# Two attention stages of a transformer block: rotation sums moved to the vector engine, low halves moved to GpSimd, two transfers reordered, task tables rearranged

## The chip, the cores and the metric

The kernel runs on one core of a Trainium2 chip. The metric is the device time of one execution in microseconds (us). The engines are TensorE (PE: matmuls, with PEld its weight loads), VectorE (DVE), ScalarE (ACT), GpSimd (POOL) and SyncE (SP), which here only issues DMAs. Each engine works through its own instructions in order; engines wait for each other on semaphores.

## What is computed

The input x is 8 batches of 512 tokens of 128 features. Four layers follow one another, each adding to x; the two layers that this change touches are the attentions.

```python
# first attention ("a"): 16 query heads, 4 key/value heads of 64, rotated, causal
x1, x2 = x[..., ::2], x[..., 1::2]
rotated = concatenate([x1 * cos - x2 * sin, x1 * sin + x2 * cos], axis=-1)   # of q and of k
att = softmax(where(mask, q @ k.T / sqrt(64), -inf));  y = att @ v;  x = x + y @ Wo
# then a mixture of 8 experts, 2 per token
# second attention ("b"): 16 query, key and value heads, no rotation, no mask
scores = q @ k.T / 8;  x = x + softmax(scores) @ v @ W_out
# then the mixture of experts again
```

## The kernel before

Numbers are kept as a high and a low half in 16 bits, so that three or so 16-bit matmuls stand for one of 32 bits. Of an exponential the high half `ph` is the 16-bit value, and the low half `pl` is `pf - ph`, the 32-bit value less the high half (`low_half`, L542). The matmul with the values (`pe_mix`) needs both.

**Steps and units.** Each attention works in 32 steps: 8 batches, 4 groups of 4 query heads. A step has 16 units: head `h` (0 to 3) and key chunk `kc` (0 to 3, 128 keys each). In the causal attention a unit is 512, 384, 256 or 128 columns wide for `kc` = 0 to 3; in the other one always 512. A unit goes: scores on PE (`S`, into PSUM tile `st`, two buffers) three units ahead, exponential on ACT (`E`, written once in 32 bits and once in 16), low half on DVE or POOL (`R`), then the mix on PE (`X`).

**Work for later steps beside it.** While a step's units run, PE also makes the projections of the step after next (`P0`.. into PSUM tile `pj`), the values of the next (`V`), and the "maxes" of the next: `m00` to `m33` are scores of head h, query tile q into the two buffers of `mx`; DVE reduces each to its maximum (L598). `m` number k waits until DVE has taken number k-2. `M0` and `M1` turn the maxima of heads 0 and 1, and 2 and 3, into rows (PE L267); ACT copies them (`N0`, `N1`, L432), and SP sends them to the tile `turned` (L722, `turned<-rows`), where the scores of head 0 or head 2 need them. `Y` turns finished heads, `W` is the output projection (once per batch, L330), `D` the division by the sum of a head, `LX`/`XL` the normalisation of the next batch, `WA` and `ST` add the output and take statistics.

**Rotation.** A projection arrives in `pj` plain and with its halves swapped. DVE multiplies the one by cosines into `rope1` and the other by sines into `rope2`, both in SBUF (`dve_rope`, tasks `C`), which frees `pj`. POOL adds the two into `qr` (`pool_rope_sum`, tasks `S` of the POOL table, L660), ACT takes the high half of it (`H`, L423), POOL the low half (`L`, L667). There are 3 such items a step: one of keys on 64 partitions, two of queries on 128. SP then sends the halves to `turned` (queries) and `kt` (keys). The second attention has no rotation: ACT and DVE take the halves straight from `pj` (L426, L577).

**What sets the order.** Each engine's table is a string: tasks of slot 0, a bar, tasks of slot 1, and so on for 16 slots; the engine runs them in exactly that order in every step. In `Attention(...)` the last argument, `low_on_dve`, names the chunks whose low halves DVE takes ((2,) in the first attention: every unit of 256 columns), and the one before, `cast_on_dve`, the chunks whose 16-bit copy DVE makes ((1, 3) in the second). The order of the DMAs is that of `sp_step`. Once a step SP also issues `zero_piece`, 516 KB of clearing of a buffer in HBM that the experts use later; nothing in the attention waits for it.

Of the kernel before, what the change touches and what calls it, by code (L numbers as in the profile page):

```python
# [101 lines left out]
def first_attention():  # L102

    pe = ("V0 S X|S M1 X m00 TX|S X m01|m02 S P0 Y0 X m03|S X m10 Y1 P1|m11 S m12 X|S X m13|S P2 X|M0 S X|"
          "W0 S W1 W2 m20 X W3|S m21 m22 P3 X|S X m23|P4 S X|S X m30|S m31 X|m32 S X m33")
    act = "U0 E|N1 E|E K0|E|E K1 H0|E|E|E|E N0|E|E|H1 E|E|XH E|E|E H2"
    dve = ("Z0 D m00 R|XK R m01|m02 R C0 m03|m10 R|D R m11|C1 R|m12 R m13 C2|R|D m20 R|WA m21 R|m22 C3 ST R LX|"
           "C4 m23 R m30 m31|D R m32|R|m33 R XL|R")
    pool = "L2 R|R|R|S0 R|R|L0 R|R S1|R|R|R|R|R L1|R S2|R|R|R"
    return Attention("a", True, True, 1, 5, 1, pe, act, dve, pool, ("L2",), (), (2,))  # L110


def second_attention():

    pe = ("S m00 X|V0 m01 S M1 X|S X|m02 S m03 V1 TX X|S m10 X Y0 m11|P0 m12 S X|S X m13 Y1|P1 S m20 X|"
          "S X M0 W0|W1 W2 S X W3 m21|S m22 X|m23 S X|m30 S X|P2 S X|S m31 X|P3 m32 S m33 X")
    act = "E U0|E|E N1|U1 E|E K0 H0|E|E K1|H1 E|E N0|E|E|E|E H2|E|E|H3 XH E"
    dve = ("D m00 R m01|Z0 m02 R m03|XK R|R Z1 m10|D R m11|L0 R|m12 R|R m13 L1 m20|D R|R|m21 m22 R WA|ST LX R|"
           "D R|m23 R L2|m30 m31 R m32|L3 m33 XL R")
    pool = "|".join(["R"] * UNITS)  # L120
    return Attention("b", False, False, GROUP, 4, 2, pe, act, dve, pool, (), (1, 3), ())
# [292 lines left out]
def act_split_high(act, m, a, s, x, before, i):  # L414
# [1240 lines left out]
```

## Time and profile before

| | |
|---|---|
| time, median of 3 runs | 2232.12 us (2230.18 to 2235.56) |
| the profiled execution | 2238.05 us, its span 2236.2 us |
| busy share of the span | PE 78%, DVE 78%, POOL 65%, ACT 59% |

The span by fortieths (55.9 us each), with the busy tenths of each engine and the granted TensorE clock in tenths:

```profile
PE   0889989989999811993699999989999999811993
DVE  5788798897988576777697978797869787576676
POOL 1787787787877556563276767676767676656563
PEclk9999999999999955997799999999999999955997
```

The first attention fills the second to the fourteenth slice, the second one the twentieth to the thirty-fourth; between and behind them lie the experts. A 9 in the PE row does not mean that matmuls are issued without pause, since the durations of matmuls overlap each other and bridge short waits.

### The profile page before, as it was taken

To read this page: it belongs to the slowest core of one execution; us is meant where nothing else is said; L and a number is where in the kernel's file an instruction comes from. 1 tells how busy PE (TensorE), PEld (TensorE's weight loads), DVE (VectorE), ACT (ScalarE), POOL (GpSimd) and SP (SyncE) were. 2 spreads that over 40 slices of the span, in tenths; PEclk is the share of its full clock that TensorE was granted. 3 is DMA by queue.
4 is the path that set the end of the run, shared out by engine and by line. 5 is a ranking of instruction groups with operands and counts; after the bars stand their busy time and mean duration, and the time that the engine had idled before them with its cause. 6 is when DMAs were issued, how large, how long until landed. Compare 5 with 4: busy or idle time off the path is not lost.

```text
span 2236.2 us, 59321 instructions
## 1 busy us (share of the span) xinstructions
PE 1750.5 (78%) x20896; PEld 1219.0 (55%) x20897; DVE 1733.4 (78%) x3967; ACT 1329.6 (59%) x2917; POOL 1452.7 (65%) x1408
## 2 busy tenths in 40 slices
PE   0889989989999811993699999989999999811993
PEld 0466666666666611772256565656565656511773
DVE  5788798897988576777697978797869787576676
ACT  3576676676766610873476767676757676510773
POOL 1787787787877556563276767676767676656563
PEclk9999999999999955997799999999999999955997
DMA  5332223232323122234333333333333332122225
GB/s 214 86 80 60 73 67 78 61 80 60 80 62 76 39 81 80 75 80 110 83 85 77 83 79 89 78 84 80 79 77 79 80 81 76 35 81 80 72 80 141
DMA packets 238976, 181.11 MB, mean 81 GB/s; under 512 B 24848, under 2 KB 231952, under 8 KB 238224
## 3 DMA queue, kind: packets, MB, share of 16 engines
q1 hardware_dynamic: 229520, 158.93, 27.3%
q0 software_dynamic: 9216, 18.96, 2.6%
q8 instruction: 153, 2.51, 0.5%
q14 instruction: 87, 0.71, 0.1%
HBM read 30.38 MB, written 56.97 MB: 39 GB/s over the span
## 4 chain that ended last, share of the span: by engine, by line
PE 44%; DVE 26%; DMA 8%; SPq 7%; issue 6%; POOL 5%; ACT 3%; DVEq 0%; POOLq 0%; ACTq 0%
DVE maxes L598 6%; PE pj L330 5%; DMA turned<-rows 5%; PE st L284 4%; DVE pl L542 4%; PE mx L249 4%; PE st L285 4%; POOL slots_in L1050 3%; PE pv L1113 3%; PE pj L207 2%; DVE ph L530 2%; PE pv L308 2%; PE pj L209 2%; PE pj L208 2%; PE pv L311 2%
## 5 line engine op out<-in xcount | busy, mean ns | idle before, releaser
L542 POOL TENSOR_TENSOR pl<-pf,ph 128x512 f16<-128x512 f32 x896 | 920.2, 1041 | 427.1 <-ACT ph L402 281.1
L400 ACT ACTIVATE pf<-st 128x512 f32<-128x512 f32 (+3 forms) x1024 | 529.7, 517 | 290.0 <-PE st L288 156.7
L598 DVE TENSOR_REDUCE maxes<-mx 128x1 f16<-128x512 f32 (+3 forms) x1024 | 576.4, 585 | 117.0 <-PE mx L249 59.6
L308 PE MATMUL pv<-vb,ph 128*128 128x66 f16 x3328 | 411.1, 193 | 27.9 <-DVE pl L542 21.8
L311 PE MATMUL pv<-vb,ph 128*128 128x64 f16 x3328 | 410.3, 194 | 0.0
L313 PE MATMUL pv<-vb,pl 128*128 128x66 f16 x3328 | 408.6, 192 | 0.0
L284 PE MATMUL st<-turned,kt 128*128 128x512 f16 (+3 forms) x1024 | 350.8, 343 | 55.0 <-DMA turned<-rows 47.6
L249 PE MATMUL mx<-kt,turned 128*128 128x512 f16 (+3 forms) x1024 | 349.0, 345 | 53.3 <-DVE maxes L598 50.2
L308 PEld LDWEIGHTS pv<-vb,ph 128*128 128x128 f16 x3328 | 313.0, 97 | 123.3 <-DVE pl L542 28.3
L402 ACT ACTIVATE ph<-st 128x512 f16<-128x512 f32 (+3 forms) x768 | 375.8, 489 | 0.0
L285 PE MATMUL st<-turned,kt 65*128 65x512 f16 (+3 forms) x1024 | 351.9, 344 | 0.0
L311 PEld LDWEIGHTS pv<-vb,ph 128*128 128x128 f16 x3328 | 310.7, 97 | 55.3 <-issue 2.4
L313 PEld LDWEIGHTS pv<-vb,pl 128*128 128x128 f16 x3328 | 311.8, 99 | 0.0
L1256 POOL DMA_INDIRECT returned<-y,to x160 | 166.4, 1040 | 130.5 <-DVE y L1220 100.5
L530 DVE CAST ph<-pf 128x512 f16<-128x512 f32 x256 | 181.8, 710 | 61.8 <-ACT pf L400 61.7
L1050 POOL DMA_INDIRECT slots_in<-kt,slot x128 | 126.0, 985 | 103.4 <-DVE slot L958 67.6
L249 PEld LDWEIGHTS mx<-kt,turned 128*128 128x128 f16 x1024 | 100.2, 98 | 139.4 <-DVE maxes L598 99.2
L542 DVE TENSOR_TENSOR pl<-pf,ph 128x256 f16<-128x256 f32 x128 | 154.5, 1207 | 8.7 <-ACT ph L402 7.8
L284 PEld LDWEIGHTS st<-turned,kt 128*128 128x128 f16 x1024 | 99.4, 97 | 113.1 <-issue 62.2
L232 PE MATMUL tr<-ident,xn 128*128 128x128 f16 x256 | 27.2, 270 | 161.8 <-DVE xn L504 160.5
L660 POOL TENSOR_TENSOR rope<-rope 128x512 f32<-128x512 f32 (+1 forms) x96 | 121.8, 1269 | 43.7 <-DVE rope L568 38.3
L667 POOL TENSOR_TENSOR el<-rope,eh 128x512 f16<-128x512 f32 (+1 forms) x96 | 116.4, 1212 | 20.6 <-ACT eh L423 20.6
(193 smaller groups left out, 3971.8 us busy)
## 6 DMA issues: line engine op xcount, KB each, us to landing
slots_in<-nothing SPq DMA_DIRECT2D x68, 516.0 KB, 5.0
turned<-eh SPq DMA_DIRECT2D x256, 128.0 KB, 2.4
kt<-eh SPq DMA_DIRECT2D x320, 64.0 KB, 2.1
turned<-el SPq DMA_DIRECT2D x256, 64.0 KB, 2.1
xb<-slots_in SPq DMA_DIRECT2D x80, 129.0 KB, 2.2
kt<-el SPq DMA_DIRECT2D x160, 64.0 KB, 2.1
kt<-xn SPq DMA_DIRECT2D x32, 256.0 KB
yt<-returned SPq DMA_DIRECT2D x32, 256.0 KB, 4.6
```

The costliest lines, as they stand in the source:

```text
L249: last = pe.matmul(m.mx[:, k % 2, 0:keys], m.qt[par][:, h, qt * P:(qt + 1) * P], m.kt[par][:, 0, hk, 0:keys], start=True, stop=not a.causa ...
L284: pe.matmul(out, m.kt[par][:, 0, hk, keys], m.qt[par][:, h, q0:T], start=True, stop=False, skip_group_check=True)
L285: last = pe.matmul(out, m.kt[par][0:HD + 1, 1, hk, keys], m.tt[par][0:HD + 1, h, q0:T], start=False, stop=not a.causal, skip_group_check=True)
L308: pe.matmul(m.pv[:, h % 2, qt, :], m.ph[:, r, q], v[:, kc, hv, 0:VW], start=first, stop=False, skip_group_check=True)
L311: pe.matmul(m.pv[:, h % 2, qt, 0:HD], m.ph[:, r, q], v[:, kc, hv, VW:VW + HD], start=False, stop=False, skip_group_check=True)
L313: last = pe.matmul(m.pv[:, h % 2, qt, :], m.pl[:, r, q], v[:, kc, hv, 0:VW], start=False, stop=(kc == NT - 1), skip_group_check=True)
L400: last = act.activation(m.pf[:, r, q0:T], m.st[:, u % 2, q0:T], ACT.Exp, scale=HD ** -0.5)
L402: last = act.activation(m.ph[:, r, q0:T], m.st[:, u % 2, q0:T], ACT.Exp, scale=HD ** -0.5)
L530: dve.tensor_copy(m.ph[:, r, q0:T], m.pf[:, r, q0:T]).then_inc(s.cast, 1)
L542: eng.tensor_tensor(m.pl[:, r, q0:T], m.pf[:, r, q0:T], m.ph[:, r, q0:T], ALU.subtract)\
L598: dve.tensor_reduce(m.maxes[:, h // 2, qt, h % 2:h % 2 + 1], m.mx[:, k % 2, 0:(qt + 1) * P if a.causal else T], AX.X, ALU.max).then_inc(s. ...
L1050: pool.indirect_dma_start(out=s.slots_in[:, :], out_offset=bass.IndirectOffsetOnAxis(ap=m.slot[:, r, k, t:t + 1], axis=0), in_=m.send[:, r ...
```

## The change

In the first attention DVE now writes one product back into `pj` itself and adds the other to it from there, so that the sum comes out of PSUM, and `pj` is free only after the sum; POOL's rotation sums are gone. For item 0 `rope1` now takes the sine product, for items 1 and 2 the cosine product as before. All low halves of the exponentials are POOL's (`low_on_dve` is empty). `zero_piece` is issued behind the second rows of maxima in both attentions. In the second attention those rows also go ahead of the last three key transfers of the pair of heads before (head 3's), which are issued at the start of the next step. All tables of both attentions but POOL's in the second are rearranged.

```diff
@@ first_attention, second_attention (a line or two of the tables)
-    act = "U0 E|N1 E|E K0|E|E K1 H0|E|E|E|E N0|E|E|H1 E|E|XH E|E|E H2"
+    act = "E U0|N1 E|E K0|E|E K1 H0|E|E|E|N0 E|E|E|E|H1 E XH|E|E|E H2"
-    act = "E U0|E|E N1|U1 E|E K0 H0|E|E K1|H1 E|E N0|E|E|E|E H2|E|E|H3 XH E"      # second attention
+    act = "E U0 N1|E|E|U1 E|E H0 K0|E|E|H1 K1 E|E|N0 E|E|E|E|H2 E XH|E|H3 E"
-    pool = "L2 R|R|R|S0 R|R|L0 R|R S1|R|R|R|R|R L1|R S2|R|R|R"
-    return Attention("a", True, True, 1, 5, 1, pe, act, dve, pool, ("L2",), (), (2,))
+    pool = "L2 R|R|R|R|R L0|R|R|R|R|R|R|R L1|R|R|R|R"
+    return Attention("a", True, True, 1, 5, 1, pe, act, dve, pool, ("L2",), (), ())
...
@@ -418,7 +418,7 @@
         head = (0, 1, 3)[i] if a.rotary else (1, 1, 3, 3)[i]
         wait(act, s.max_scored, before.count(UNITS, NT * head + 1))
     if a.rotary:
-        wait(act, s.rope_sum, x.count(3, i + 1))
+        wait(act, s.p_free, x.count(a.projections, 2 * i + 1))
         rows = HD if i == 0 else P
         act.activation(m.eh[0:rows, i, :], m.qr[0:rows, (3 * x.g + i) % 2, :], ACT.Copy).then_inc(s.split_high, 1)
     else:
@@ -557,19 +557,24 @@
 def dve_rope(dve, m, a, s, x, i):
-    item = (i + 1) // 2
-    r = (3 * x.g + item) % 2
+
     wait(dve, s.projected, x.count(a.projections, i + 1))
-
-    wait(dve, s.rope_sum, x.count(3, item - 1))
     out = m.pj[:, :]
+    if i % 2:
+        dve.tensor_tensor(m.rope1[:, :], out, m.cos[:, :], ALU.mult).then_inc(s.p_free, 1)
+        return
+    item = i // 2
+    rows = HD if i == 0 else P
     if i == 0:
-        dve.tensor_tensor(m.rope1[0:HD, r, :], out[0:HD, :], m.cos[0:HD, :], ALU.mult)
-        dve.tensor_tensor(m.rope2[0:HD, r, :], out[HD:P, :], m.sin[HD:P, :], ALU.mult).then_inc(s.p_free, 1)
-    elif i % 2:
-        dve.tensor_tensor(m.rope1[:, r, :], out, m.cos[:, :], ALU.mult).then_inc(s.p_free, 1)
+        dve.tensor_tensor(m.rope1[0:HD, :], out[HD:P, :], m.sin[HD:P, :], ALU.mult)
+        dve.tensor_tensor(out[0:HD, :], out[0:HD, :], m.cos[0:HD, :], ALU.mult).then_inc(s.rotated, 1)
     else:
-        dve.tensor_tensor(m.rope2[:, r, :], out, m.sin[:, :], ALU.mult).then_inc(s.p_free, 1)
+        dve.tensor_tensor(out, out, m.sin[:, :], ALU.mult).then_inc(s.rotated, 1)
+    wait(dve, s.rotated, x.count(3, item + 1))
+
+    wait(dve, s.split_low, x.count(3, item - 1))
+    dve.tensor_tensor(m.qr[0:rows, (3 * x.g + item) % 2, :], out[0:rows, :], m.rope1[0:rows, :], ALU.add)\
+       .then_inc(s.p_free, 1)
 
 def dve_split_low(dve, m, a, s, x, i):
@@ -651,16 +656,6 @@
 
-def pool_rope_sum(pool, m, a, s, x, i):
-    wait(pool, s.p_free, x.count(a.projections, 2 * i + 1))
-
-    wait(pool, s.split_low, x.count(3, i - 1))
-    r = (3 * x.g + i) % 2
-    rows = HD if i == 0 else P
-    pool.tensor_tensor(m.qr[0:rows, r, :], m.rope1[0:rows, r, :], m.rope2[0:rows, r, :], ALU.add)\
-        .then_inc(s.rope_sum, 1)
-
-
 def pool_split_low(pool, m, a, s, x, i):
     wait(pool, s.split_high, x.count(3, i + 1))
     rows = HD if i == 0 else P
@@ -678,8 +673,6 @@
                 at, there = (st, ahead) if ahead < UNITS else (n, ahead - UNITS)
                 if there % NT not in a.low_on_dve:
                     low_half(pool, m, a, s, at, there)
-            elif task[0] == "S" and x is not None:
-                pool_rope_sum(pool, m, a, s, x, int(task[1]))
             elif task[0] == "L" and x is not None:
                 pool_split_low(pool, m, a, s, x, int(task[1]))
@@ -706,9 +699,9 @@
         sp.dma_start(m.qt[par][HD:P, h, :], m.el[half, i, :]).then_inc(s.placed[h], 16)
 
-def sp_place_keys(sp, m, a, s, x, p, i):
+def sp_place_keys(sp, m, a, s, x, p, i, heads=(0,)):
     par = x.g % 2
-    for j in range(1 if a.kv == 1 else 2):
+    for j in heads:
         hk = (x.g // 2) % 2 if a.kv == 1 else 2 * p + j
         placed = s.keys_placed if a.kv == 1 else s.placed[2 * p + j]
         half = slice(j * HD, (j + 1) * HD)
@@ -731,7 +724,6 @@
 
     n, n2 = st.next(), st.next().next()
-    zero_piece(sp, m, g, slots_in, st.b * STEPS + st.g + 2)
     if a.rotary:
         if prep:
@@ -739,6 +731,7 @@
             sp_place_queries(sp, m, s, n, 1, 2)
         if main:
             sp_place_rows(sp, m, s, st, 1)
+        zero_piece(sp, m, g, slots_in, st.b * STEPS + st.g + 2)
         if queries:
             wait(sp, s.split_low, n2.count(3, 1))
             sp_place_keys(sp, m, a, s, n2, 0, 0)
@@ -750,6 +743,10 @@
         return
     if main:
         sp_place_rows(sp, m, s, st, 1)
+    if prep:
+
+        sp_place_keys(sp, m, a, s, n, 1, 3, heads=(1,))
+    zero_piece(sp, m, g, slots_in, st.b * STEPS + st.g + 2)
     for p in range(2):
         if queries:
             wait(sp, s.p_free, n2.count(a.projections, 2 * p + 1))
@@ -758,7 +755,7 @@
             sp_place_rows(sp, m, s, n, 0)
         if queries:
             wait(sp, s.p_free, n2.count(a.projections, 2 * p + 2))
-            sp_place_keys(sp, m, a, s, n2, p, 2 * p + 1)
+            sp_place_keys(sp, m, a, s, n2, p, 2 * p + 1, heads=(0,) if p else (0, 1))
 
 def attention_sp(sp, m, a, s, g, slots_in):
@@ -1387,7 +1384,7 @@
         m.ph = sb("ph", [P, RING, T], F16)
         m.pl = sb("pl", [P, RING, T], F16)
         rope = sb("rope", [P, 6, T], F32)
-        m.rope1, m.rope2, m.qr = (rope[:, 2 * i:2 * i + 2, :] for i in range(3))
+        m.rope1, m.qr = rope[:, 0, :], rope[:, 2:4, :]
         m.rs = sb("rs", [P, 2, NT], F32)
         m.y = sb("y", [P, NT, GROUP, HD], F32)
         m.yt = sb("yt", [P, HEADS // 2, T], F32)
```

What the tables do is shown by the order of the instructions. First DVE, in the middle of a step of the first attention that has no output projection, before:

```order
L598 TENSOR_REDUCE maxes<-mx 128x1
L570 TENSOR_TENSOR rope<-pj,cos 128x512
L598 TENSOR_REDUCE maxes<-mx 128x1 x2
L572 TENSOR_TENSOR rope<-pj,sin 128x512
L542 TENSOR_TENSOR pl<-pf,ph 128x256
L552 RECIPROCAL rs<-pv 128x4
L554 TENSOR_TENSOR y<-pv,rs 128x4x64
L598 TENSOR_REDUCE maxes<-mx 128x1 x3
L570 TENSOR_TENSOR rope<-pj,cos 128x512
```

and after; `maxes<-mx` is a maximum, `rs`/`y` the division, `rope<-pj` and `pj<-pj` the products, `rope<-pj,rope` the sum:

```order
L603 TENSOR_REDUCE maxes<-mx 128x1 x2
L564 TENSOR_TENSOR rope<-pj,cos 128x512
L603 TENSOR_REDUCE maxes<-mx 128x1 x2
L572 TENSOR_TENSOR pj<-pj,sin 128x512
L576 TENSOR_TENSOR rope<-pj,rope 128x512
L552 RECIPROCAL rs<-pv 128x4
L554 TENSOR_TENSOR y<-pv,rs 128x4x64
L603 TENSOR_REDUCE maxes<-mx 128x1 x4
L564 TENSOR_TENSOR rope<-pj,cos 128x512
```

The row `pl<-pf,ph` is gone (a step has four of it); a sum has come behind the sine product (a step has three), and the maxima are spread a little differently around them.

POOL in the middle of such a step, before:

```order
L542 TENSOR_TENSOR pl<-pf,ph 128x512
L542 TENSOR_TENSOR pl<-pf,ph 128x384
L660 TENSOR_TENSOR rope<-rope 128x512
L542 TENSOR_TENSOR pl<-pf,ph 128x128
L542 TENSOR_TENSOR pl<-pf,ph 128x512
L542 TENSOR_TENSOR pl<-pf,ph 128x384
L667 TENSOR_TENSOR el<-rope,eh 128x512
L542 TENSOR_TENSOR pl<-pf,ph 128x128
L660 TENSOR_TENSOR rope<-rope 128x512
```

and after:

```order
L542 TENSOR_TENSOR pl<-pf,ph 128x512
L542 TENSOR_TENSOR pl<-pf,ph 128x384
L542 TENSOR_TENSOR pl<-pf,ph 128x256
L542 TENSOR_TENSOR pl<-pf,ph 128x128
L542 TENSOR_TENSOR pl<-pf,ph 128x512
L542 TENSOR_TENSOR pl<-pf,ph 128x384
L542 TENSOR_TENSOR pl<-pf,ph 128x256
L662 TENSOR_TENSOR el<-rope,eh 128x512
L542 TENSOR_TENSOR pl<-pf,ph 128x128
```

The low halves of 256 columns now stand between the others, and the rows `rope<-rope` (sums) are gone.

SP in the second attention, around the end of a step (the waits that a row names in brackets are those ahead of it), before:

```order
L715 DMA kt<-eh 64x512 [waits b_p_free]
L716 DMA kt<-eh 64x512
L717 DMA kt<-el 64x512
L715 DMA kt<-eh 64x512
L716 DMA kt<-eh 64x512
L717 DMA kt<-el 64x512
L727 DMA slots_in<-nothing 128x8x258
L722 DMA turned<-rows 1x2x512 [waits b_max_kept]
L704 DMA turned<-eh 64x2x512 [waits b_p_free]
```

and after:

```order
L708 DMA kt<-eh 64x512 [waits b_p_free]
L709 DMA kt<-eh 64x512
L710 DMA kt<-el 64x512
L715 DMA turned<-rows 1x2x512 [waits b_max_kept]
L708 DMA kt<-eh 64x512
L709 DMA kt<-eh 64x512
L710 DMA kt<-el 64x512
L720 DMA slots_in<-nothing 128x8x258
L697 DMA turned<-eh 64x2x512 [waits b_p_free]
```

The rows of maxima (`turned<-rows`) have moved ahead of three of the six key transfers and of the zeroing.

## Rows read from the trace of the kernel before

**Rows 1.** Busy us by stretch: PE, PEld, DVE, ACT, POOL, then clock and DMA

```profile
120.00:740.00 620.00, 565.89 (x7285) 407.01 (x7281) 526.73 (x1053) 428.28 (x1125) 487.47 (x504) 1.00 0.28 70
...
1120.00:1880.00 760.00, 701.70 (x8411) 456.91 (x8410) 628.98 (x1151) 518.63 (x968) 522.34 (x454) 0.98 0.32 80
```

**Rows 2.** Waits of PE, 120 to 740 us: us in total, times, longest

```profile
PE mx L249 <- DVE maxes L598: 26.0, 20, 1.3
PE pv L308 <- DVE pl L542: 20.3, 27, 0.8
...
PE st L284 <- DMA turned<-rows: 0.5, 1, 0.5
PE pv L308 <- POOL pl L542: 0.4, 1, 0.4
```

**Rows 3.** The chain of waits between 120 and 740 us, by line

```profile
by line: DVE pl L542 13.8%; PE pj L330 8.3%; PE mx L249 7.0%; PE st L284 6.3%; DVE maxes L598 5.6%; PE pj L207 5.3%; DVE rope L572 5.2%; PE st L285 5.0%; PE pj L209 4.6%; PE pj L208 4.5%; issue 4.1%; PE pv L308 3.8%; PE tr L321 3.7%; PE pv 
```

**Rows 4.** Groups by shape, 120 to 740 us: busy us, mean ns | idle before

```profile
L542 DVE TENSOR_TENSOR pl<-pf,ph 128x256 f16<-128x256 f32 x112 | 139.2, 1243 | 0.9
L542 POOL TENSOR_TENSOR pl<-pf,ph 128x512 f16<-128x512 f32 x112 | 136.0, 1215 | 33.4 <-ACT ph L402 32.2
...
L542 POOL TENSOR_TENSOR pl<-pf,ph 128x384 f16<-128x384 f32 x112 | 102.2, 912 | 34.2 <-ACT ph L402 34.2
...
L660 POOL TENSOR_TENSOR rope<-rope 128x512 f32<-128x512 f32 x56 | 71.2, 1272 | 0.0
...
L542 POOL TENSOR_TENSOR pl<-pf,ph 128x128 f16<-128x128 f32 x112 | 53.9, 482 | 27.5 <-ACT ph L402 27.5
...
L554 DVE TENSOR_TENSOR y<-pv,rs 128x256 f32<-128x256 f32 x112 | 47.6, 425 | 3.8
...
L572 DVE TENSOR_TENSOR rope<-pj,sin 128x512 f32<-128x512 f32 x56 | 38.7, 690 | 16.5 <-PE pj L209 14.3
```

**Rows 5.** Groups by shape, 120 to 740 us, an output added out of PSUM

```profile
L522 DVE TENSOR_TENSOR x<-pj,x 128x512 f32<-128x512 f32 x7 | 4.8, 692 | 12.9 <-PE pj L330 12.9
```

**Rows 6.** Order of time, DVE, then POOL, from 308.5 us: start, us

```profile
308.55 2.35 DVE L542 TENSOR_TENSOR pl<-pf,ph 128x256 f16<-128x256 f32 x1
...
308.98 1.26 POOL L660 TENSOR_TENSOR rope<-rope 128x512 f32<-128x512 f32 x1
310.20 2.59 POOL L542 TENSOR_TENSOR pl<-pf,ph 128x128 f16<-128x128 f32 x3
```

**Rows 7.** Order of time, DVE, 318.9 to 319.6 us

```profile
319.08 0.41 DVE L542 TENSOR_TENSOR pl<-pf,ph 128x256 f16<-128x256 f32 x1
```

**Rows 8.** Waits of PE, 1120 to 1880 us

```profile
PE st L284 <- DMA turned<-rows: 38.7, 24, 2.5
PE mx L249 <- DVE maxes L598: 17.4, 22, 1.9
```

**Rows 9.** Order of time, SP, 1394 to 1397 us

```profile
1395.37 0.60 SPq L727 DMA_DIRECT2D slots_in<-nothing  x1
1396.01 0.63 SPq L722 DMA_DIRECT2D turned<-rows  x1
```

**Rows 10.** Order of time, ACT and PE, around the same rows

```profile
1394.04 0.57 ACT L432 ACTIVATE rows<-tr 2x512 f16<-2x512 f32 x1
...
1400.08 0.38 PE L284 MATMUL st<-turned,kt 128*128 128x512 f16 x1 [1.76 <-DMA turned<-rows]
```

**Rows 11.** DMAs of 1120 to 1880 us: KB each, median us to landing

```profile
kt<-eh SPq DMA_DIRECT2D x226, 64.0 KB, 2.1
slots_in<-nothing SPq DMA_DIRECT2D x28, 516.0 KB, 4.9
```

**Rows 12.** Order of time, PE, `Y` of three steps of the second attention

```profile
1374.06 0.41 PE L321 MATMUL tr<-ident,y 128*128 128x128 f32 x2
...
1396.61 0.41 PE L321 MATMUL tr<-ident,y 128*128 128x128 f32 x2
...
1421.10 0.52 PE L321 MATMUL tr<-ident,y 128*128 128x128 f32 x3
```

More of the change, by code:

```diff
@@ L102, in first_attention @@
 def first_attention():
-    pe = ("V0 S X|S M1 X m00 TX|S X m01|m02 S P0 Y0 X m03|S X m10 Y1 P1|m11 S m12 X|S X m13|S P2 X|M0 S X|"
-          "W0 S W1 W2 m20 X W3|S m21 m22 P3 X|S X m23|P4 S X|S X m30|S m31 X|m32 S X m33")
-    act = "U0 E|N1 E|E K0|E|E K1 H0|E|E|E|E N0|E|E|H1 E|E|XH E|E|E H2"
-    dve = ("Z0 D m00 R|XK R m01|m02 R C0 m03|m10 R|D R m11|C1 R|m12 R m13 C2|R|D m20 R|WA m21 R|m22 C3 ST R LX|"
-           "C4 m23 R m30 m31|D R m32|R|m33 R XL|R")
-    pool = "L2 R|R|R|S0 R|R|L0 R|R S1|R|R|R|R|R L1|R S2|R|R|R"
-    return Attention("a", True, True, 1, 5, 1, pe, act, dve, pool, ("L2",), (), (2,))
-def second_attention():
-    pe = ("S m00 X|V0 m01 S M1 X|S X|m02 S m03 V1 TX X|S m10 X Y0 m11|P0 m12 S X|S X m13 Y1|P1 S m20 X|"
-          "S X M0 W0|W1 W2 S X W3 m21|S m22 X|m23 S X|m30 S X|P2 S X|S m31 X|P3 m32 S m33 X")
-    act = "E U0|E|E N1|U1 E|E K0 H0|E|E K1|H1 E|E N0|E|E|E|E H2|E|E|H3 XH E"
-    dve = ("D m00 R m01|Z0 m02 R m03|XK R|R Z1 m10|D R m11|L0 R|m12 R|R m13 L1 m20|D R|R|m21 m22 R WA|ST LX R|"
-           "D R|m23 R L2|m30 m31 R m32|L3 m33 XL R")
+    pe = ("S V0 X m00 M1 m01|S X TX|S m02 X P0|m03 m10 Y0 S X|S X Y1|P1 m11 S X m12|S m13 X P2|S X|S M0 X|"
+          "S m20 m21 X W0 W1 W2 W3|S m22 X|S P3 X m23|S m30 X|S X|S m31 P4 X m32|S X m33")
+    act = "E U0|N1 E|E K0|E|E K1 H0|E|E|E|N0 E|E|E|E|H1 E XH|E|E|E H2"
+    dve = ("m00 D Z0 XK R|R m01|m02 R C0 m03|R|D m10 R|m11 C1 R|R m12 m13|R C2|D R m20|WA m21 m22 ST LX R|"
+           "R m23 C3|R m30|D m31 R|C4 R m32 m33|R|R XL")
+    pool = "L2 R|R|R|R|R L0|R|R|R|R|R|R|R L1|R|R|R|R"
+    return Attention("a", True, True, 1, 5, 1, pe, act, dve, pool, ("L2",), (), ())
+def second_attention():
+    pe = ("m00 S X V0|M1 m01 S m02 X|S X V1|S m03 TX X m10|S X Y0|m11 P0 S X|m12 S X P1 m13|Y1 S m20 X|"
+          "S W0 W1 m21 X M0|W2 W3 S m22 X|S m23 X|S m30 X|S P2 X|m31 S X|m32 S P3 X|m33 S X")
+    act = "E U0 N1|E|E|U1 E|E H0 K0|E|E|H1 K1 E|E|N0 E|E|E|E|H2 E XH|E|H3 E"
+    dve = ("m00 D Z0 R|R|m01 m02 R m03 XK|R Z1 m10|D R|R L0|m11 m12 R|R m13 L1 m20|D R m21 WA|R m22 m23 ST|R LX|"
+           "m30 R|D L2 R|m31 R m32|R L3|m33 XL R")
     pool = "|".join(["R"] * UNITS)
@@ L132, in __init__ @@
         if a.rotary:
-            self.rope_sum, self.split_low = new(f"{phase}_rope_sum"), new(f"{phase}_split_low")
+            self.rotated, self.split_low = new(f"{phase}_rotated"), new(f"{phase}_split_low")
         self.placed = [new(f"{phase}_placed{h}") for h in range(GROUP)]
```

## The prediction, made before the changed kernel was run

> **What bounds the kernel now.** I read the stretches first. In the middle of both attentions PE is busy for 91 to 92% of the time, at a granted clock of 1.00 and 0.98; DVE is busy for 85 and 83%, POOL for 79 and 69% [rows 1]. The durations of matmuls overlap, so short waits hide under that 91%, and the views that count are the waits of PE and the chain. Each stretch holds 28 of the 32 steps of its attention (the first 112 low halves of each width, four to a step, the second 28 zeroings [rows 4, 11]), so I reckon by the step and multiply by 32. That makes 22.1 us a step in the first, 27.1 in the second.
>
> First attention: PE waits 26.0 us for maxima and 20.3 us for low halves, both of them DVE's, and only 0.5 us for a DMA and 0.4 us for POOL [rows 2]. The chain says the same more strongly: DVE's low halves alone are 13.8% of it [rows 3], 0.138 x 620 = 86 us, or 3.06 us a step. They are 256 columns wide and take 1243 ns in the mean [rows 4]. That mean hides two cases. At 319.08 us one takes 0.41 us [rows 7]. At 308.55 another takes 2.35 us; under it POOL runs a rotation sum from 308.98, and low halves from 310.20 of which the first, of 128 columns and so about 0.4 us, ends near 310.6 [rows 6]. DVE's instruction ends only after that: most of the 2.35 us is waiting for POOL, and everything behind it in DVE's queue, the maxima above all, waits too.
>
> Second attention: PE waits 38.7 us, 24 times, for the rows of maxima to land, and 17.4 us for maxima [rows 8]. One case in full: ACT has the rows ready at 1394.04 + 0.57 = 1394.61. SP is still issuing key transfers, then issues the zeroing at 1395.37 and the rows only at 1396.01 [rows 9, 10]. They let PE go on at 1400.08, 4.1 us after their issue began, where a transfer of 64 KB takes 2.1 us and the zeroing 4.9 us [rows 10, 11]: they wait behind the zeroing. PE stands for 1.76 us.
>
> **First attention, part by part.** *Low halves leave DVE.* Four a step at 1.243 us: 4.97 us less of DVE's time, 3.06 us of it on the chain.
>
> *Sums come to DVE.* Three a step. The nearest row is an addition of PSUM and SBUF into SBUF, 512 columns, 0.692 us [rows 5]. Each sum waits for DVE's own product before it; where DVE already waits so, between reciprocal and division, 112 of them cost 3.8 us of idling, 0.03 us each [rows 4]. So 3 x 0.72 = 2.2 us a step. The product written back into PSUM is a form that the trace lacks. Its twin into SBUF takes 0.690 us [rows 4]. Nearest rows on either side for product and sum: 0.425 us (half the columns, both ways out of PSUM) and 1.272 us (POOL's sum). I take 0.69, to which three rows of the same shape are nearest; the ends would move a step by -0.8 and +1.7 us.
>
> How much of the sums lies on the path? The sine products are 5.2% of the chain, 32.2 us of their 38.7 busy [rows 3, 4], so 83%. The sums of items 1 and 2 stand right behind them: 2 x 0.72 x 0.83 = 1.2 us a step. The key item's sum I leave at nothing, as neither of its products shows in the leading shares of the chain; if that cover is gone it costs 0.7 us. Net on the chain: 3.06 - 1.20 = 1.86 us a step. From the other side, PE's own waits on DVE are 46.3/28 = 1.65 us a step.
>
> *POOL.* It loses three sums of 1.27 us, 3.8 us a step, and gains four low halves of 256 columns. Between 482 ns (128 columns) and 912 ns (384) [rows 4] that is 1.9 to 3.7 us; the middle, 0.70 each, gives 2.8. So POOL goes from 487/28 = 17.4 us a step to about 16.4. It isn't the bound at 20 us a step. It can still be late: the low half of the widest unit takes 1.215 us and now has one more in front of it in each head.
>
> *`pj` and the wait for the sum.* `pj` comes free one sum later, three times a step. In the tables the next projection stands a slot or more behind; that hides 0.7 us, and if it doesn't, the cost is in the ends above. *Zeroing behind the rows* moves nothing here: the one wait for a DMA was 0.5 us. *Output projection in one piece*: PE runs it without exponentials beside it in one step of four; I count nothing, since ACT and POOL idle in that step anyway, but gain nothing there either for part of the time.
>
> When 1.65 to 1.86 us go, another wait is next (POOL's low halves, PE's own issue). I take 1.3 us a step, 32 x 1.3 = 42 us. The ends are 0 and 32 x 1.86 = 60 us.
>
> **Second attention.** The rows can be issued when ACT has them, near 1394.6 in the case above, because only three of the six key transfers and no zeroing stand ahead. With 0.6 us of issue and 2.1 us of landing they are there by 1397.3. PE stopped at 1400.08 - 1.76 = 1398.32, so a microsecond is left, and `N1` moves from slot 2 to slot 0 of ACT's table. SP now waits for these rows ahead of head 3's keys and the zeroing; these are wanted many slots later and by nobody, and I cost that at nothing. The wait was 38.7/28 = 1.38 us a step. Two steps show what it is worth: the one from 1374.06 to 1396.61, which had no such wait, takes 22.55 us, the next, to 1421.10, takes 24.49 us [rows 12]: 1.9 us for a wait of 1.76. Against that, DVE is at 83% and carries a normalisation in one step of four, where PE then waits for maxima. I take 1.1 us a step, 35 us; the ends are 0 and 44 us. The clock was 0.98; without pauses some of that may come back, and I add 1 us (ends 0 and 8).
>
> **Sum.** 42 + 35 + 1 = 78 us off the profiled execution's 2238.05 us gives 2160. It was 5.9 us above the median of 2232.12, so on the scale of the runs 2154 us.
>
> One rule speaks against the first part. The Trainium skill (Perfetto Trace Analysis, "Optimizing Scalar/DVE Operations") warns that GpSimd and DVE share an SBUF read port, so that shifting work between the two might not help. By it the first attention would give nothing, and the sum would be 2196 us. That is the second case below. The Trainium skill (SBUF — State Buffer, "Who interferes with whom") narrows this to DVE instructions with two SBUF inputs; by it the new sums, with one input in PSUM, wait for nobody, and the low halves were the ones that did. By that rule, the 2.35 us beside the 0.41 us agree [rows 6, 7].
>
> **The cases.**
> - *The forecast*, 2154 us: 0.62. Its own range is 2135 to 2180.
> - *POOL takes DVE's place in the first attention*: 0.13. For it: POOL was busy 79% of the time, its low halves now stand in one queue with three splits of rotated halves, and shorter steps squeeze them. Against: PE waited 0.4 us for POOL in 28 steps, and POOL's work shrinks by 1 us a step. Then only the second attention gains: 2232 - 36 = 2196 us.
> - *Both run to their ends*: 0.13. The whole 1.86 us, the whole 1.38 us and the clock: 60 + 44 + 8 = 112, so 2120 us. For it: the step of 22.55 us shows PE running nearly without waits. Against: DVE is still above 80%.
> - *DVE gets longer*, slower: 0.08. If the low halves only waited in time that DVE had to spare, what counts is their bare 0.41 us, 1.7 us a step, against 2.2 us for three sums in front of the maxima: 0.5 us worse a step, 16 us, and if a denser DVE also makes the maxima, and so the rows, late in the second attention, nothing comes back there: 2248 us. It decides once less than 2.2 of the 4.97 us lie on the path; the chain says 3.06.
> - *No change*: 0.04. The rows land sooner, but other waits fill both gaps.
>
> A measurement of this kernel tells about 0.2% (4.5 us) from no change. The first three cases are faster, 0.88 in all; 0.04 the same; 0.08 slower. The range runs from a little below the third case to above the second, with room for dearer sums and a second attention that gives half: 2115 to 2212 us.
>
> **What would show it.** In the first attention: no DVE low half; sums near 0.69 us on DVE; waits of PE for maxima well under 26.0 us; DVE's low halves gone from the chain; steps near 20.8 us; POOL's 256 columns near 0.70 us. Wrong would be: sums over 0.9 us, or a new wait of PE for POOL's low halves over 15 us. In the second: the wait for rows under 5 us of the 38.7, the rows issued ahead of the zeroing, steps near 26 us. The forecast is wrong as a whole if either attention's steps stay as long as they were.

## The result and the profile after

The changed kernel takes 2131.12 us in the median of four runs (2126.76 to 2131.56), against 2231.15 us before: 0.955 of the time, with a 95% interval of 0.953 to 0.957, or 100 us less. The forecast was 2154 us, 78 us less. The result lies in the whole range (2115 to 2212 us), but 4 us below the 2135 to 2180 us that the forecast's own case had.

Where the time went is plainest by steps. A step is taken from the first `Y` of one to the first `Y` of the next; steps differ by what else they carry, so there are three kinds (means over the full steps of each attention, from the traces):

| us a step | first: plain | with normalisation | with output projection | second: plain | with normalisation | with output projection |
|---|---|---|---|---|---|---|
| before | 20.5 | 21.5 | 26.5 | 22.8 and 25.0 | 28.2 | 31.7 |
| after | 18.6 | 21.4 | 25.5 | 22.1 | 24.7 | 29.9 |

From the first of these marks to the last the first attention went from 670.5 to 633.7 us (37 less), the second from 799.8 to 732.8 us (67 less), and what lies between them stayed at 358 us. So the traces differ by some 104 us there, and the timed medians by 100. Weighted as the kinds of step occur, a step of the first attention now takes 21.0 us in the mean (the prediction looked for steps near 20.8) and one of the second 24.7 (it looked for 26).

In the order of time on PE (start, length in us), these rows mark a plain step of the first attention, 18.41 us:

```profile
290.71 0.28 PE L321 MATMUL tr<-ident,y 128*128 128x128 f32 x1
...
309.12 0.39 PE L321 MATMUL tr<-ident,y 128*128 128x128 f32 x2
```

and these one of the second; they answer to [rows 12]:

```profile
1315.37 0.30 PE L321 MATMUL tr<-ident,y 128*128 128x128 f32 x1
...
1337.43 0.30 PE L321 MATMUL tr<-ident,y 128*128 128x128 f32 x1
```

22.06 us, where the steps before took 22.55 and 24.49. The page's chain of waits now has 61% on PE, where it was 44%:

```profile
PE 61%; DVE 19%; issue 6%; POOL 6%; DMA 4%; ACT 3%; SPq 1%; DVEq 0%; POOLq 0%; ACTq 0%
```

The busy times by stretch (us, then PE, PEld, DVE, ACT, POOL, clock, DMA) answer to [rows 1]; PE is at 95 and 98%, and the clock of the second attention is 1.00 where it was 0.98:

```profile
120.00:700.00 580.00, 552.39 (x7211) 407.32 (x7212) 463.70 (x1014) 426.93 (x1113) 434.01 (x525) 1.00 0.29 75
...
1095.00:1785.00 690.00, 676.98 (x8342) 446.26 (x8340) 590.66 (x1140) 513.44 (x959) 521.79 (x448) 1.00 0.35 87
```

PE's waits in the first attention, 120 to 700 us, answer to [rows 2] (total, times, longest). Those for low halves are gone, those for maxima are 9.6 us instead of 26.0, and a new one has come: for `pj`, which is free only after DVE's sum.

```profile
PE mx L249 <- DVE maxes L603: 9.6, 16, 1.3
PE pj L222 <- DVE rope L576: 8.6, 27, 0.4
PE mx L249 <- DMA turned<-el: 3.9, 6, 1.0
```

The same chain by line answers to [rows 3]; DVE's low halves, its first entry before, are no longer among the leading ones:

```profile
by line: PE pj L330 8.7%; PE st L285 7.8%; PE st L284 7.7%; PE mx L249 7.6%; DVE maxes L603 5.8%; PE pj L207 5.1%; PE pv L308 4.3%; PE tr L321 4.2%; PE pj L209 4.1%; PE pj L208 4.1%; PE pv L311 3.9%; PE pv L313 3.8%; POOL pl L542 3.5%; DVE 
```

The groups by shape of the same stretch (busy us, mean ns | idle before) answer to [rows 4] and [rows 5]. The 256-column low half takes POOL 671 ns, the product into PSUM 698 ns, the sum 691 ns.

```profile
L542 POOL TENSOR_TENSOR pl<-pf,ph 128x256 f16<-128x256 f32 x110 | 73.9, 671 | 23.8 <-ACT ph L402 23.8
...
L572 DVE TENSOR_TENSOR pj<-pj,sin 128x512 f32<-128x512 f32 x55 | 38.4, 698 | 8.0 <-PE pj L209 4.2
L576 DVE TENSOR_TENSOR rope<-pj,rope 128x512 f32<-128x512 f32 x55 | 38.0, 691 | 1.9
...
L496 DVE TENSOR_SCALAR xn<-x,mean,rstd 128x128 f32<-128x128 f32 x24 | 20.3, 907 | 0.0
```

And PE's waits in the second attention, 1095 to 1785 us, answer to [rows 8]: none for the rows of maxima.

```profile
PE mx L249 <- DVE maxes L603: 8.0, 7, 1.1
PE pj L330 <- DVE el L582: 2.5, 7, 0.4
```

### The profile page after: what moved, and what is told of

Read it like the earlier page. It is cut to its first block, busy times and chain, and to the rows that moved or that the text cites. A ratio compares the mean times of both kernels' runs of the same rounds, so it can differ in the third digit from the quotient of the medians.

```text
span 2129.7 us, 59157 instructions
## 1 busy us (share of the span) xinstructions
PE 1723.1 (81%) x20896; PEld 1217.7 (57%) x20897; DVE 1636.2 (77%) x3935; ACT 1332.7 (63%) x2917; POOL 1404.7 (66%) x1440
## 4 chain that ended last, share of the span: by engine, by line
PE 61%; DVE 19%; issue 6%; POOL 6%; DMA 4%; ACT 3%; SPq 1%; DVEq 0%; POOLq 0%; ACTq 0%
PE mx L249 7%; PE st L284 6%; PE st L285 6%; PE pj L330 6%; DVE maxes L603 4%; PE pv L308 4%; PE pv L311 3%; PE pv L313 3%; PE pj L207 3%; PE pv L1110 3%; DVE xn L496 3%; PE pj L209 2%; PE pj L208 2%; POOL slots_in L1047 2%; POOL pl L542 2%
## 5 line engine op out<-in xcount | busy, mean ns | idle before, releaser
L542 POOL TENSOR_TENSOR pl<-pf,ph 128x512 f16<-128x512 f32 (+3 forms) x1024 | 994.8, 994 | 393.2 <-ACT ph L402 287.5
L249 PE MATMUL mx<-kt,turned 128*128 128x512 f16 (+3 forms) x1024 | 343.1, 342 | 27.1 <-DVE maxes L603 22.4
L232 PE MATMUL tr<-ident,xn 128*128 128x128 f16 x256 | 27.1, 271 | 160.0 <-DVE xn L504 159.3
L530 DVE CAST ph<-pf 128x512 f16<-128x512 f32 x256 | 145.9, 570 | 8.4 <-ACT pf L400 6.3
L662 POOL TENSOR_TENSOR el<-rope,eh 128x512 f16<-128x512 f32 (+1 forms) x96 | 111.0, 1156 | 38.1 <-ACT eh L423 37.9
L1110 PE MATMUL pv<-w,turned 128*128 x640 | 114.3, 273 | 17.7 <-issue 14.0
L285 PEld LDWEIGHTS st<-turned,kt 65*128 65x128 f16 x1024 | 99.8, 97 | 34.8 <-issue 0.6
```

Of the source, the lines that this page charges most:

```text
L249: last = pe.matmul(m.mx[:, k % 2, 0:keys], m.qt[par][:, h, qt * P:(qt + 1) * P], m.kt[par][:, 0, hk, 0:keys], start=True, stop=not a.causa ...
L285: last = pe.matmul(out, m.kt[par][0:HD + 1, 1, hk, keys], m.tt[par][0:HD + 1, h, q0:T], start=False, stop=not a.causal, skip_group_check=True)
L542: eng.tensor_tensor(m.pl[:, r, q0:T], m.pf[:, r, q0:T], m.ph[:, r, q0:T], ALU.subtract)\
L1110: pe.matmul(out.rearrange("p (x d) -> p x d", x=2), high, both, start=(c == 0 and i == 0), stop=False, skip_group_check=True)
```

## The experiments

All times below are medians; the ratio is to the kernel before, run beside it on the same chip. They fall into three questions: what the second attention's 61 us are (the changed kernel less `a_only`), what the first one's 39 us are, and what is left.

**Halving the change: the first attention alone.**

```diff
  (every edit of the change but these, which stay as before:)
  second_attention: pe, act, dve
  sp_step, second attention: zeroing first, six key transfers together
```

> Everything that changes in the first attention, the second one and its SP order as before. The traces of before and after put 38 us on the first attention: 2231 - 38 = 2193 us, give or take 5. If the second attention's gain hung on the first (it should not, since the two are separate loops), the time would fall by more.

2191.68 us, 0.982 (0.980 to 0.985): 39 us. Its first attention's steps are those of the changed kernel (18.5, 21.4, 25.6 us), its second's close to those of before (792 us from mark to mark, against 800). So the first part gives its gain without the second, and what is left for the second attention is the larger: 61 us, where the prediction had 36 to its 42 for the first. The second part without the first was not run.

### The second attention

**SP's order alone.**

```diff
-    zero_piece(...)                      # at the start of the step
     sp_place_rows(sp, m, s, st, 1)
+    sp_place_keys(sp, m, a, s, n, 1, 3, heads=(1,))
+    zero_piece(...)
```

> The kernel before with the new order of SP's DMAs alone (rows of maxima ahead of head 3's keys and of the zeroing), all tables and engines as before. If the rows' wait is what the second attention lost, and the clock fell with it, PE's wait for the rows goes from 42 us to under 8, the second attention's clock from 0.98 to 1.00, and the time falls by 35 to 60 us. If it is the rearranged tables that gave the 67 us there, it falls by under 20 us. The first attention should not move (within 3 us) by either.

2174.17 us, 0.975 (0.972 to 0.978): 57 us. Its plain steps are 22.55 us, all of them; PE's wait for rows is gone. This run moves the first attention's zeroing too, which gives nothing: that attention takes 667.7 us, and 667.9 in `zero_behind_only` below, where it is not moved.

**The tables alone.**

```diff
 second_attention:
-    pe = ("S m00 X|V0 m01 S M1 X|...        act = "E U0|E|E N1|...
+    pe = ("m00 S X V0|M1 m01 S m02 X|...    act = "E U0 N1|E|E|...     (dve likewise)
```

> The kernel before with the second attention's new tables alone, SP's order as before. If SP's order was the cause, the rows still wait behind the keys and the zeroing, PE still waits 25 to 40 us for them, and the time falls by 5 to 20 us. If the tables (rows of maxima made in slot 0 of ACT's table, the normalisation moved) carry it, the time falls by 40 us or more.

2198.20 us, 0.986 (0.983 to 0.990): 33 us, between the two expectations. PE's waits between 1120 and 1820 us:

```profile
PE st L284 <- DMA turned<-rows: 27.9, 23, 2.0
PE mx L249 <- DVE maxes L598: 8.0, 7, 1.1
```

The wait for rows shrinks by a quarter (from 38.7 us in 760 us) and the one for maxima by half (it was 17.4 us). The steps with normalisation go from 28.2 to 25.9 us. So the tables are worth 33 us by themselves, and 57 + 33 is far more than 61: in part both remove the same wait.

**The zeroing alone.**

```diff
     n, n2 = st.next(), st.next().next()
-    zero_piece(...)                      # second attention
     ...
     sp_place_rows(sp, m, s, st, 1)
+    zero_piece(...)                      # the six key transfers stay ahead of the rows
```

> The kernel before with the second attention's zeroing issued behind the rows of maxima and nothing else: the rows still wait for all six key transfers, tables as before. SP's full new order gave 57 us there. If the rows' landing behind the zeroing was the larger part of the 4.1 us from issue to use (a small transfer takes 2.1), this alone gives 30 to 50 us and PE's wait for the rows falls from 42 us to under 12. If the time lost was SP's issuing of keys ahead of the rows, it gives under 15 us and PE still waits over 25 us.

2174.96 us, 0.973 (0.970 to 0.977): 58 us, more than the 30 to 50 expected, and all that the whole new order gave. PE's wait for maxima is as before, there is none for rows; and the order of time, SP and then PE, shows how one line does it:

```profile
PE mx L249 <- DVE maxes L598: 17.4, 22, 1.9
...
1375.20 0.64 SPq L722 DMA_DIRECT2D turned<-rows  x1
1375.88 0.39 SPq L727 DMA_DIRECT2D slots_in<-nothing  x1
...
1378.29 0.38 PE L284 MATMUL st<-turned,kt 128*128 128x512 f16 x1
```

The rows are issued at 1375.20, and the scores that need them start at 1378.29 without a wait: they landed within 3.1 us. Before, with the zeroing ahead, it was 4.1 us [rows 9, 10], and the rows' issue began 0.6 us later for the zeroing's own. PE was ready for them only 2.3 us after that issue began (1396.01 to 1398.32), and waited for the rest.

**The changed kernel with each half of the new order undone.**

```diff
 after_zero_first:   zero_piece back at the start of the step
 after_keys_whole:   heads=(1,) call gone; all six key transfers ahead of the rows
```

> The changed kernel with the second attention's zeroing issued first in the step again; rows still ahead of head 3's keys. It tells the zeroing's part from the keys' part. If the rows landed late because they queued behind the zeroing's 516 KB, they take about 4 us again, PE waits 10 to 30 us for them in the second attention, and the time rises by 10 to 35 us. If the gain came from issuing them ahead of the three key transfers (1.9 us of issue), it rises by under 8 us.

> The changed kernel with head 3's keys issued with head 2's again, ahead of the rows; the zeroing stays behind the rows. Putting the zeroing first in the changed kernel cost 1 us. If either of the two new positions alone is enough with the new tables, this too costs under 4 us. If it is the keys that matter, the rows come 1.9 us later, PE waits for them again (over 10 us in all) and the time rises by 8 to 25 us.

2132.32 us, 0.957 (0.952 to 0.962), and 2129.25 us, 0.954 (0.950 to 0.957): neither is needed once the tables are new, as long as the other is there. The first was expected to cost 10 to 35 us if the rows' queueing behind the zeroing mattered, and that had just mattered by 58; it costs 1 us, as the other reading (under 8) allowed, in which the place ahead of the three keys gives the gain. The trace of `after_zero_first` says why (SP, then PE):

```profile
1311.01 0.59 SPq L720 DMA_DIRECT2D slots_in<-nothing  x1
1311.69 0.63 SPq L715 DMA_DIRECT2D turned<-rows  x1
...
1317.50 0.38 PE L284 MATMUL st<-turned,kt 128*128 128x512 f16 x1
```

The zeroing is again ahead of the rows, but they are issued 5.8 us ahead of the scores that need them (1311.69 to 1317.50), where before it was 2.3 us. The new tables bring PE's turning of the maxima to the start of its slot, ACT's copy ahead of the next exponentials, and leave a projection and a maximum before those scores. That lead covers a landing of 4 us. But the tables are only one part of it. `b_tables_only` has the same tables with the zeroing and all six key transfers ahead of the rows, and PE still waits 27.9 us there. One such case (SP, then PE; ACT had the rows ready at 1327.30):

```profile
1329.06 0.59 SPq L727 DMA_DIRECT2D slots_in<-nothing  x1
1329.69 0.63 SPq L722 DMA_DIRECT2D turned<-rows  x1
...
1333.80 0.38 PE L284 MATMUL st<-turned,kt 128*128 128x512 f16 x1 [1.11 <-DMA turned<-rows]
```

SP was still issuing head 3's three key transfers when the rows were ready, so the lead is 3.0 us (1329.69 to 1332.69), and the rows are there 4.1 us after their issue began. The second attention, from mark to mark, takes 764.7 us with both ahead of the rows, and 732.8 to 732.9 us with either behind them or both. So splitting off head 3's keys is worth 32 us under the new tables if the zeroing stays first, and nothing if it doesn't.

### The first attention

**Each move alone, and both, with the old tables.**

```diff
 lows_on_pool:      Attention("a", ..., ("L2",), (), ())       # and nothing else
 sums_on_dve:       dve_rope as changed, POOL's S tasks gone; low_on_dve stays (2,)
 moves_old_tables:  both
```

> The kernel before with low_on_dve empty: all low halves of the first attention on POOL, rotation sums still there too, tables as before. POOL then has about 20.2 us of work in a step of 22 (17.4 + 2.7). If DVE's low halves were the loss because they waited for POOL's port, DVE is freed and the time falls by 5 to 25 us although POOL is crowded. If POOL's crowding decides, PE waits for POOL's low halves by over 40 us and the time rises by 10 to 40 us.

> The kernel before with the rotation sums on DVE out of PSUM alone; low halves of 256 columns stay on DVE, tables as before but for POOL's sums, SP as before. POOL falls from 17.4 to about 13.6 us a step, DVE gains 2.2 us. If the price of DVE's low halves is waiting for POOL's port, an emptier POOL makes them cheaper (mean well under 1243 ns, perhaps 700 to 1000) and the time moves little, -15 to +15 us. If DVE's time simply adds up, DVE is 2.2 us longer a step and the time rises by 30 to 70 us.

> Both moves (sums on DVE, low halves on POOL), tables and SP order as before. All low halves on POOL alone gave nothing. If the two moves are the gain and the tables a trifle, the time falls by 25 to 40 us of the first attention's 39. If the rearranged tables carry it, it falls by under 15 us.

| | median us | ratio | first attention, plain / normalisation / output |
|---|---|---|---|
| `lows_on_pool` | 2234.76 | 1.002 (1.000 to 1.004) | 19.8 / 22.8 / 26.8 |
| `sums_on_dve` | 2231.12 | 1.002 (1.000 to 1.004) | 19.5 / 22.4 / 27.3 |
| `moves_old_tables` | 2220.91 | 0.997 (0.995 to 0.999) | 18.9 / 21.9 / 27.1 |
| all of the change (`a_only`) | 2191.68 | 0.982 (0.980 to 0.985) | 18.5 / 21.4 / 25.6 |

Each move alone shortens the plain steps and lengthens the others, for nothing in the sum. For `lows_on_pool` neither expectation came, 5 to 25 us less or 10 to 40 more. Low halves on POOL only, waits of PE and then the normalisation on DVE, 120 to 700 us:

```profile
PE pv L308 <- POOL pl L542: 21.7, 20, 1.3
PE mx L249 <- DVE maxes L598: 15.4, 6, 2.8
...
L496 DVE TENSOR_SCALAR xn<-x,mean,rstd 128x128 f32<-128x128 f32 x24 | 24.4, 1077 | 0.0
...
L496 DVE TENSOR_SCALAR xn<-x,mean,rstd x24: 332/336/3542, 199.9 to 650.3; 128x128 f32<-128x128 f32 x24
```

PE waits 21.7 us for POOL instead of 20.3 us for DVE, and the normalisation's instruction takes 1077 ns in the mean, 399 before. The last line (shortest, median and longest in ns) shows what that mean hides: most of them take 0.33 us, and in most of these steps the first of the four takes 3.5 us. At 199.86 us it starts while POOL runs from one instruction into the next, and it ends at 203.4, when POOL pauses. PE's six waits for maxima, up to 2.8 us, are as many as the steps with normalisation in this stretch and come within 6 us behind its start; so this is where that step's growth to 22.8 us lies. The sums on DVE only, by shape, and the stretch's busy times:

```profile
L542 DVE TENSOR_TENSOR pl<-pf,ph 128x256 f16<-128x256 f32 x106 | 60.3, 568 | 0.0
...
L576 DVE TENSOR_TENSOR rope<-pj,rope 128x512 f32<-128x512 f32 x52 | 35.9, 691 | 1.8
...
120.00:700.00 580.00, 536.48 (x6850) 378.35 (x6851) 481.05 (x1072) 404.80 (x1058) 356.37 (x395) 1.00 0.28 71
```

With POOL at 61% instead of 79%, DVE's low half falls from 1243 to 568 ns, less than the 700 to 1000 expected. The four of a step then cost 2.3 us instead of 5.0, and the three sums fill what came free. DVE's time doesn't add up; it depends on what POOL does beside it.

Both moves together give 7 us (2 to 12) in the timed runs; the profiled execution, the fastest of them, has 16 us less in its first attention. A plain step gains 1.6 us, the steps with normalisation and with the output projection lose half a microsecond each. PE's waits there:

```profile
PE mx L249 <- DVE maxes L603: 19.8, 26, 2.2
PE pj L207 <- DVE rope L576: 8.6, 27, 0.3
...
PE pj L330 <- DVE rope L576: 3.2, 7, 0.5
```

PE waits 19.8 us for maxima and 11.8 us for `pj`, busy until a sum is done: the old tables set the next projection too close behind. So of the first attention's 39 us, 21 (by the traces, 654.6 to 633.2 us in `a_only`) to 32 (by the times) come from rearranging the tables under the engines' new loads; the zeroing, the only other thing that `a_only` moves, gave nothing here (`sp_only`). What the new tables would do without the moves was not tried.

**A sum of two SBUF operands.** The second product goes to SBUF and the sum reads both from there.

```diff
-        dve.tensor_tensor(out, out, m.sin[:, :], ALU.mult).then_inc(s.rotated, 1)
+        dve.tensor_tensor(m.rope2[:, :], out, m.sin[:, :], ALU.mult).then_inc(s.rotated, 1)
```

> The changed kernel with the second product written to SBUF instead of back into PSUM, so that DVE's sum reads two SBUF operands; nothing else moves. If a DVE instruction with two SBUF operands waits for POOL's running instructions, as the low halves did (0.41 us alone, up to 2.35 us), the sums go from 0.69 us to 1.2 us or more in the mean, PE's waits for DVE in the first attention grow, and the time rises by 10 to 50 us. If what was slow was the 16-bit output or the width, the sums stay at 0.69 us and the time within 4 us of the changed kernel's.

2137.01 us, 0.958 (0.953 to 0.963), 6 us above the changed kernel's median, within the interval of the ratio; in the trace the first attention is 6.6 us longer. The sum's shortest, median and longest time in ns, the groups by shape, and PE's new wait, 120 to 700 us:

```profile
L576 DVE TENSOR_TENSOR rope<-rope x82: 682/1014/1387, 125.2 to 698.7; 128x512 f32<-128x512 f32 x54, 64x512 f32<-64x512 f32 x28
...
L542 POOL TENSOR_TENSOR pl<-pf,ph 128x256 f16<-128x256 f32 x109 | 87.9, 806 | 23.7 <-ACT ph L402 23.7
...
L576 DVE TENSOR_TENSOR rope<-rope 128x512 f32<-128x512 f32 x54 | 55.2, 1022 | 1.8
...
PE pj L222 <- DVE rope L576: 17.1, 27, 1.1
```

The sum on 128 partitions goes from 691 to 1022 ns, POOL's 256-column low half from 671 to 806 ns, and PE's wait for `pj` from 8.6 to 17.1 us. The quickest sum takes 682 ns, as it did out of PSUM, so reading from SBUF is not slower by itself; what varies is the wait. So the operand's place is what makes DVE wait for POOL here, in the direction that was expected, but with less than the 1.2 us and the 10 us of that expectation, and its price is at the edge of what the runs tell. The Trainium skill (SBUF — State Buffer, "Who interferes with whom") says that a DVE instruction with two SBUF inputs contends with a GpSimd one that reads SBUF, and one with at most one SBUF input doesn't, outside the 2-port performance modes. By that, the trace agrees on the sums; both sides were slowed in the mean, not DVE alone. The same section names `tensor_scalar` among the operations that can enter such a mode. The normalisation's instruction is one, with one SBUF tensor, and the traces have it slowed beside POOL; no run here shows which mode it ran in.

### What is left

**The normalisation spread.** The step with normalisation stood out in the changed kernel, 21.4 against 18.6 us, and its instruction had gone from 399 to 907 ns. Here it is in the kernel before, by shape, 120 to 740 us:

```profile
L496 DVE TENSOR_SCALAR xn<-x,mean,rstd 128x128 f32<-128x128 f32 x24 | 8.2, 399 | 0.0
```

```diff
-    dve = ("...|R|D m10 R|m11 C1 R|R m12 m13|R C2|D R m20|WA m21 m22 ST LX R|"
+    dve = ("...|R A0|D m10 R|m11 C1 R|R m12 m13 A1|R C2|D R m20 A2|WA m21 m22 ST A3 R|"
```

`A0` to `A3` are the four instructions of `LX`, and the second attention has them in slots 4, 6, 8 and 10 in the same way.

> The changed kernel with the next batch's normalisation on DVE (four instructions of 0.9 us, slowed by POOL, issued in one run in one step of four) spread over four slots, in both attentions. Such a step takes 21.3 us in the first attention against 18.4 for its neighbours, and 24.7 against 22.1 in the second, and PE waits 1.1 to 1.3 us for maxima in it. If the run of 3.6 us in front of the maxima is what these steps lose, they shorten by about 1 to 1.5 us each, 14 steps, and the time falls by 12 to 22 us below the changed kernel's. If DVE's total decides (it idles 0.5 to 0.7 us in these steps), the time stays within 5 us.

2108.73 us, 0.944 (0.940 to 0.947): 22 us below the changed kernel. The step takes 19.5 us in the first attention and 23.3 in the second, 1.9 and 1.4 us less. By shape, and PE's waits, 120 to 680 us:

```profile
L505 DVE TENSOR_SCALAR xn<-x,mean,rstd 128x128 f32<-128x128 f32 x24 | 12.1, 506 | 0.0
...
PE pj L222 <- DVE rope L586: 8.2, 27, 0.3
PE mx L249 <- DMA turned<-el: 4.2, 7, 0.9
```

The instruction itself fell from 907 to 506 ns, and the wait for maxima from 9.6 to 3.0 us.

**The values' projection behind the mix.** `"S V0 X m00` becomes `"S X V0 m00`, on top of that.

> The kernel with the spread normalisation, and in the first attention's slot 0 of PE the values' projection behind the unit's mix instead of ahead of it. PE waited 8.2 us in 27 steps there for pj, which is free only after DVE's sum. If that wait is on the path, 0.3 us a step, the time falls by 6 to 10 us below 2109 us. If the values' projection is due for the tasks behind it (ACT's copy of the values, the next maxima), the wait moves and the time stays within 3 us.

2107.24 us, 0.945 (0.941 to 0.949): the same. The wait for `pj` is gone, and others have taken its place:

```profile
PE mx L249 <- DMA turned<-el: 8.6, 12, 2.3
PE mx L249 <- DVE maxes L613: 6.6, 15, 0.5
```

Its 8.2 us turned up as 4.4 us more for the queries' transfer and 3.6 us more for maxima. `norm_spread` is the version I would keep; it beats both kernels.

## Why the prediction was right, and where it was not

*Direction, and the first bound.* Right. DVE's low halves held PE up by waiting for POOL; without them the chain is PE's, and PE's waits on DVE for maxima and low halves fell from 46.3 us to 9.6, with 8.6 us of a new one for `pj`. Taking them off DVE was not enough, though: by itself it gave nothing (`lows_on_pool`).

*The first attention's 42 us.* The measured 39 us agree in size, by luck: the step that led there did not hold. I put the gain on the moves alone, 1.86 us a step on the chain cut to 1.3, and the tables at nothing. With the old tables the moves give 1.6 us in plain steps but only 7 us in all, since the steps with output projection and normalisation got longer. The two covers that I priced at nothing, "the next projection stands a slot or more behind" and "output projection in one piece", were the ones that failed or paid: PE waits for `pj` behind a sum with old tables (11.8 us) and with new ones (8.6 us at `V0`). Grouped output projections come in a step 1.5 us shorter than in `moves_old_tables`; that it is the grouping and not another row of the tables was not separated.

*Prices.* Sum 0.691 us (forecast 0.69), product into PSUM 0.698 (0.69), POOL's 256 columns 0.671 (0.70), POOL 434/580 = 75% busy. The normalisation on DVE I did not price at all. It went from 399 to 907 ns: 4 x 0.5 us in a step whose length stayed at 21.4 us while its neighbours lost 1.9. The rule that I went by has DVE's instructions with two SBUF inputs wait for POOL; this one has a single one, and it was slowed as well.

*The second attention's 36 us.* The term that was too small, by 25 us. The wait's own 1.38 us a step were right in size: all of it went, 38.7 us in the stretch of [rows 8] and 42.1 us over the whole attention. But I cut them to 1.1, and I took the clock at 1 us. Moving the zeroing alone took 56.3 us off the stretch between the marks (799.8 to 743.5) for 42.1 us of waiting. The other 14 us fit work at a lower clock: 0.98 instead of 1.00 over 800 us is 16 us. The trace of before shows it in stretches of 10 us (busy times, then the clock in the third column from the end):

```profile
1650.00:1660.00 10.00, 9.91 (x120) 7.04 (x120) 5.91 (x14) 5.36 (x10) 5.02 (x5) 1.00 0.08 20
1660.00:1670.00 10.00, 10.00 (x118) 6.25 (x116) 9.40 (x20) 7.67 (x15) 7.55 (x7) 1.00 0.53 133
1670.00:1680.00 10.00, 8.19 (x87) 5.14 (x87) 6.34 (x12) 6.15 (x12) 4.94 (x5) 0.83 0.18 42
```

The pause in the third of them is a wait for the rows, in the order of time on PE:

```profile
1671.81 0.38 PE L284 MATMUL st<-turned,kt 128*128 128x512 f16 x1 [1.81 <-DMA turned<-rows]
```

The granted clock of this stretch and the next is 0.83 and 0.85, so part of each ran at 1.2 instead of 2.4 GHz. With the zeroing behind the rows, the whole stretch is at 1.00; the second line is `b_tables_only`:

```profile
1120.00:1820.00 700.00, 680.09 (x8328) 448.72 (x8326) 622.37 (x1140) 512.39 (x958) 515.36 (x448) 1.00 0.34 86
...
1120.00:1840.00 720.00, 681.42 (x8375) 447.11 (x8372) 605.78 (x1145) 520.45 (x962) 524.97 (x450) 1.00 0.33 84
```

That second line sets a bound to the reading. In `b_tables_only` PE still stood 23 times for the rows in 700 us, up to 2.0 us each, and the clock is 1.00 all the same. So a pause does not always cost clock, and what tells the two cases apart stays open.

I had both numbers, 0.98 before and the two neighbouring steps that differed by 1.9 us for a wait of 1.76, and read the second as the price of the wait without seeing that other steps lost more. 0.02 of the 845 us between 1080 and 1925 would have been 17 us. The end that I gave the clock, 8 us, was too low. Another part is the tables: with the zeroing moved alone the attention takes 743.5 us, with all of the change 732.8, and I had put no gain on its tables beyond `N1`.

*What held the rows up.* Half right. "They wait behind the zeroing" is what decides with the old tables; the three key transfers, which I named beside it, cost nothing once the zeroing is behind the rows (2174.96 against 2174.17 us). Under the new tables it takes both to hold the rows up, and either one moved is enough. The earlier slot of `N1`, which I mentioned in passing, is not enough cover by itself: with both still ahead PE waited 27.9 us.

*The rivals.* POOL took DVE's place only in `lows_on_pool`, where its sums were still there. The end of both (2120 us) was nearer to the measured 2131 us than the forecast, on the second attention's side. The slower case, DVE's total deciding, is `sums_on_dve` at its purest: 2.2 us of sums added to DVE and no loss, since its low halves became cheaper by 2.7 us.

## What to carry to other kernels

Before a large transfer that nobody waits for goes out, look at what small one stands behind it: one line moved gave 58 us by itself, where the whole change gave 100. The price of a wait of PE is its length and, where the granted clock dips behind it, the slower work after it; take that from the share that the clock is short of 1.00 over the whole stretch. When work is moved between engines, the order tables are part of the move: judge them together, and look at the steps that carry something extra one by one.

## What the runs showed of the hardware

- A DVE instruction of 256 columns with two SBUF operands took 0.41 us where it began in a pause of POOL's, 1.24 us in the mean beside a POOL busy for 79% and 0.57 us beside one busy for 61% and without its sums. Share and place of POOL's work changed together, so neither is shown to set the price alone.
- The normalisation's instruction (one SBUF tensor, two scalars, 128 columns) took 399, 506, 907 or 1077 ns in the mean of four runs, and between 0.33 and 3.5 us in one of them (`lows_on_pool`), where the long ones lay beside a POOL that ran without a pause.
- PE's granted clock, 1.00 while it worked through, was 0.83 and 0.85 over the two stretches of 10 us at and behind a pause of 1.8 us; over a whole attention with such a pause in most steps it was 0.98. With 23 pauses of up to 2.0 us in 700 us (`b_tables_only`) it was 1.00.
